# A cross-attention and ternary FFN kernel: a lead-in with longer DMA rows, the softmax exponential taken out of PSUM behind the transpose, and K widened straight from PSUM

### What is the reference?

```python
x = x + xattn(layernorm(x), ctx, Wq, Wkv, Wout)
x = x + ffn(layernorm(x), w_gate, w_up, w_down)

def xattn(q, latent_kv, Wq, Wkv, Wout):     # 16 heads of 16
    qp, kv = q @ Wq.T, latent_kv @ Wkv.T
    k, v = split(kv, 2)                      # both 256 wide
    scores = einsum('bhqd,bhkd->bhqk', qh, kh) / sqrt(16)
    attn = softmax(where(causal, scores, finfo.min))
    return einsum('bhqk,bhkd->bhqd', attn, vh) @ Wout.T
def qlinear(x, w):                           # ffn: qlinear(silu(gate) * up, w_down)
    wq = clip(round(w / (mean|w| + eps)), -1, 1)        # ternary weights
    xq = clip(round(x / s), -128, 127)                  # s = max|x| / 127 + eps, by token
    return (xq @ wq.T) * scales
```

### What was edited?

Eight things change.

- **Loads.** x comes in parts of 1, 2 and 4 tiles instead of 2, 2 and 3. The context is laid out so that two consecutive rows of a batch are one row of 512 bytes (they were rows of 256 bytes), with 28 partitions a load instead of 56. Wkv is laid out as 4 consecutive rows to a partition, 1 KB in one piece (it was 4 pieces of 256 bytes). ACT issues the two context loads ahead of Wq instead of behind it.
- **No doubling.** ACT's instruction that wrote Wkv twice side by side (`twice`, line 323) goes. PE makes the two copies itself, with ordinary products against the identity, 64 columns of output at a time (8 for Wkv, 4 for each half of the context). `wkvT` and `ctxT` become two jobs each, and DVE and ACT read one of each.
- **Only tile 0** of the first layer norm is done ahead by DVE (`DV = 1`, it was 2). Tile 1 goes through POOL.
- **Warming.** The further products without use are 3 and 1, they were 3 and 2.
- **K** of the first pair is widened by DVE from PSUM (2 x 448 elements). The rest of K of the first eight batches is widened from PSUM too: one half by DVE (1344 elements), the other by ACT (4 x 336 elements, `head_mask` as scale). The copy to kT and POOL's six widenings of these batches go.
- **Exponential.** The shifted scores, without the exponential, are transposed, and ACT takes the exponential in the reading of the two banks (it was a copy). ACT's instruction of 896 elements goes, in each of 8 slots. The Silu table is loaded after that of pair 7, in slot 8 instead of slot 7.
- **Readers.** ACT reads all of v, xT and woT; DVE read 6 of xT, half of v, and woT.
- **Order.** K of the second eight batches is made in slot 0 (it was slot 2), the slot's xT stands first.

```diff
-LN1_SLOTS = {-1: [2], 0: [3], 1: [4], 2: [5], 3: [6]}
+LN1_SLOTS = {-1: [1, 2], 0: [3], 1: [4], 2: [5], 3: [6]}
...
-WARM_MORE = {('wkvT', 0): 3, ('ctxT', 0): 2}
-X_PARTS = [(0, 2), (2, 4), (4, 7)]
+WARM_MORE = {('wkvT', 1): 3, ('ctxT', 0): 1}
+X_PARTS = [(0, 1), (1, 3), (3, 7)]
...
-ACT_LOADS = ['wkv0', 'wq0', 'ctx2', 'ctx3', 'tables', 'twice']
+ACT_LOADS = ['wkv0', 'ctx2', 'ctx3', 'wq0', 'tables']
...
-VECTOR_READS = [('ctxT', 0), ('xT', 1), ('xT', 2), ('xT', 3), ('xT', 4), ('xT', 5), ('xT', 6), ('k', 0, K_REST, (1,)),
-                ('k', 1, K_ALL, (1,)), ('v', 0), ('v', 1), ('woT', 0)]
+VECTOR_READS = [('wkvT', 1), ('ctxT', 0), ('k', 0, K_FIRST, (0, 1)), ('k', 0, K_REST, (1,)), ('k', 1, K_ALL, (1,))]
...
-WIDENINGS = {(-1, 'vector'): [(0, 0, 0)],
-             (-1, 'gpsimd'): [(0, 1, 0)],
-             (0, 'gpsimd'): [(0, 0, 1), (0, 1, 1)],
-             (1, 'gpsimd'): [(0, 0, 2), (0, 1, 2)],
-             (2, 'gpsimd'): [(1, 0, 0), (1, 1, 0)],
-             (3, 'gpsimd'): [(1, 0, 1), (1, 1, 1)]}
+WIDENINGS = {2: [(1, 0, 0), (1, 1, 0)],
+             3: [(1, 0, 1), (1, 1, 1)]}
...
-    DV = 2
+    DV = 1
...
-                eng.dma_start(ctx_sb[S * par:S * par + S, :, c, :],
-                              ctx_512[b0:2 * PJ * (c + 1):2, 0:S, :].rearrange("b k l -> k b l")).then_inc((ctx_in, ctx2_in)[c], 16)
...
-                eng.dma_start(wkv_in_sb[:, :, :], wkv.rearrange("(o p) c -> p o c", p=P)).then_inc(wkv_in, 16)
+                eng.dma_start(ctx_sb[S // 2 * i:S // 2 * i + S // 2, :, :],
+                              ctx_512[i::4, 0:S, :].rearrange("b (k e) l -> k b (e l)", e=2)).then_inc(ctx_in, 16)
...
+                eng.dma_start(wkv_sb[:, :, :], wkv.rearrange("(p o) c -> p o c", o=4)).then_inc(wkv_in, 16)
...
+                for h in range(RH):
+                    last = nc.scalar.activation(k_wide[:, i, hf, h, 2 * S * j0:2 * S * j1], bank[:, 0:2 * S * (j1 - j0)],
+                                                ACT.Copy, scale=head_mask[:, h:h + 1])
...
+                for hf in job[3]:
+                    last = nc.vector.tensor_tensor(k_wide[:, i, hf, :, 2 * S * j0:2 * S * j1],
...
-                last = copy(pT[:, i % 2, n0:n0 + 4 * 2 * S].rearrange("p (m b q) -> p m b q", m=4, b=2),
-                            bank[:, :].rearrange("p (m b q) -> p m b q", m=4, b=2)[:, :, :, 0:S])
+                last = nc.scalar.activation(pT[:, i % 2, n0:n0 + 4 * 2 * S].rearrange("p (m b q) -> p m b q", m=4, b=2),
+                                            bank[:, :].rearrange("p (m b q) -> p m b q", m=4, b=2)[:, :, :, 0:S], ACT.Exp)
...
-                    nc.scalar.activation(probs[:, u % R, :, 0:S], probs[:, u % R, :, 0:S],
-                                         ACT.Exp).then_inc(exp_ready, 1)
...
+                if u == NP - 1:
+                    load_tables(ACT.Silu)
```

More of the change, by code:

```diff
@@ L30 @@
 WARM_PRODUCTS = 9
[L31 to L32 removed]
+WARM_MORE = {('wkvT', 1): 3, ('ctxT', 0): 1}
+X_PARTS = [(0, 1), (1, 3), (3, 7)]
 SYNC_LOADS = ['x0', 'ctx0', 'ctx1', 'x1', 'x2', 'f0', 'wo0', 'f1', 'f2']
[L35 removed]
+ACT_LOADS = ['wkv0', 'ctx2', 'ctx3', 'wq0', 'tables']
 K_FIRST, K_REST, K_ALL = (0, 1), (1, 4), (0, 4)
[L41 to L42 removed]
+MISC_JOBS = {-1: [('wkvT', 0), ('wkvT', 1), ('ctxT', 0), ('wqT', 0), ('k', 0, K_FIRST, (0, 1)), ('xT', 0), ('q', 0, 1), ('ctxT', 1)],
+             0: [('xT', 1), ('k', 0, K_REST, (0,)), ('k', 1, K_ALL, (0,)), ('k', 0, K_REST, (1,)), ('k', 1, K_ALL, (1,)),
+                 ('q', 1, 2), ('v', 0), ('v', 2)],
              1: [('xT', 2), ('xT', 3), ('q', 2, 4)],
[L44 removed]
+             2: [('v', 1), ('v', 3)],
              3: [('woT', 0), ('xT', 4), ('xT', 5), ('q', 4, 6)],
@@ L284, in x_part, with widen @@
             return next(i for i, (a, b) in enumerate(X_PARTS) if a <= t < b)
[L286 to L295, removed]
+        def widen(eng, ops, c, hf, g):
+            j0, j1 = KEY_GROUPS[c][g]
+            cols = slice(2 * S * j0, 2 * S * j1)
+            n = 2 * S * (j1 - j0)
+            const(eng, "head_mask")
+            wait_read(eng, *[job for job in K_JOBS if job[1] == c and job[2][0] <= j0 < job[2][1] and hf in job[3]])
+            ops.tensor_tensor(k_wide[:, c, hf, :, cols], kT[:, c, hf, None, cols].to_broadcast([P, RH, n]),
+                              head_mask[:, 0:RH, None].to_broadcast([P, RH, n]),
+                              ALU.mult).then_inc(kw_ready[c][g], 1)
         x_v = x.rearrange("b s c -> (b s) c").rearrange("(t p) c -> p t c", p=P)
@@ L341, in read_misc @@
             if kind == "wkvT":
-                last = copy(wkvT[:, :], bank[:, :])
+                last = copy(wkvT[:, :].rearrange("l (p o) -> l o p", o=4)[:, 2 * i:2 * i + 2, :],
+                            bank[:, 0:2 * P].rearrange("l (o p) -> l o p", o=2))
             elif kind == "ctxT":
-                last = copy(ctxT[:, 0:KT], bank[:, 0:KT])
+                last = copy(ctxT[:, KT // 2 * i:KT // 2 * i + KT // 2].rearrange("l (k e) -> l e k", e=2),
+                            bank[:, 0:KT // 2].rearrange("l (e k) -> l e k", e=2))
+            elif kind == "k" and job in WIDE and reader(job) == "scalar":
+                const(eng, "head_mask")
+                (j0, j1), (hf,) = job[2:]
+                for h in range(RH):
+                    last = nc.scalar.activation(k_wide[:, i, hf, h, 2 * S * j0:2 * S * j1], bank[:, 0:2 * S * (j1 - j0)],
+                                                ACT.Copy, scale=head_mask[:, h:h + 1])
+            elif kind == "k" and job in WIDE:
+                const(eng, "head_mask")
+                (j0, j1), hfs = job[2:]
+                width = 2 * S * (j1 - j0)
+                for hf in job[3]:
+                    last = nc.vector.tensor_tensor(k_wide[:, i, hf, :, 2 * S * j0:2 * S * j1],
+                                                   bank[:, None, width * (hf - hfs[0]):width * (hf - hfs[0]) + width].to_broadcast([P, RH, width]),
+                                                   head_mask[:, 0:RH, None].to_broadcast([P, RH, width]), ALU.mult)
             elif kind == "k":
@@ L474, in _ @@
                                         ALU.pow).then_inc(rstd_first, 1)
-            widen(pool, nc.gpsimd, -1, "gpsimd")
             first_layer_norm(-1)
             def widen_k(s):
-                widen(pool, nc.gpsimd, s, "gpsimd")
+                for c, hf, g in WIDENINGS.get(s, []):
+                    widen(pool, nc.gpsimd, c, hf, g)
             def second_variance(s):
@@ L913, in write_values @@
                 assert misc_no[jobs[1]] == misc_no[jobs[0]] + 1
-                wait_read(pe, ("wkvT", 0), ("ctxT", 0))
+                wait_read(pe, ("wkvT", 0), ("wkvT", 1), ("ctxT", 0), ("ctxT", 1))
                 pe.wait_ge(pads_ready, 1)
@@ L936, in write_misc @@
                     const(pe, "ident")
-                    pe.wait_ge(wkv_ready, 1)
-                    for o in range(4):
-                        last = nc.tensor.transpose(bank[:, P * o:P * o + P],
-                                                   wkv_sb[:, o, :, :].rearrange("p e l -> p (e l)"), ident[:, :])
-                elif kind == "ctxT":
-                    pe.wait_ge(ctx_in, 32)
-                    pe.wait_ge(ctx2_in, 32)
-                    for j in range(PJ):
-                        last = nc.tensor.transpose(bank[:, 2 * S * j:2 * S * j + 2 * S], ctx_sb[:, j, :, :].rearrange("p c l -> p (c l)"),
-                                                   ident[0:2 * S, 0:2 * S])
+                    pe.wait_ge(wkv_in, 16)
+                    for o in range(2):
+                        for c in range(2):
+                            last = mm(bank[Q * c:Q * c + Q, P * o:P * o + P], wkv_sb[:, 2 * i + o, :], ident[:, :],
+                                      start=True, stop=True)
+                elif kind == "ctxT":
+                    pe.wait_ge(ctx_in, 64)
+                    for e in range(2):
+                        for c in range(2):
+                            last = mm(bank[Q * c:Q * c + Q, 2 * S * e:2 * S * e + 2 * S],
+                                      ctx_sb[:, 2 * c + i, L * e:L * e + L], ident[0:2 * S, 0:2 * S], start=True, stop=True)
                 elif kind == "k":
@@ L950, in write_misc @@
                     n = 2 * S * (j1 - j0)
-                    wait_read(pe, ("wkvT", 0), ("ctxT", 0))
+                    wait_read(pe, ("wkvT", 0), ("wkvT", 1), ("ctxT", 0), *[("ctxT", 1)] * (j1 > 2))
                     for k, hf in enumerate(hfs):
@@ L1004, in scores @@
                 wait_read(pe, *[job for job in Q_JOBS if job[1] == u])
+                wait_read(pe, *[job for job in WIDE if job[1] == c and job[2][0] <= j < job[2][1]])
                 for g, (j0, _) in enumerate(KEY_GROUPS[c]):
                     if j0 == j:
-                        pe.wait_ge(kw_ready[c][g], HALVES)
+                        pe.wait_ge(kw_ready[c][g], sum(cg == (c, g) for ws in WIDENINGS.values() for cg in [(w[0], w[2]) for w in ws]))
```

56 lines of the change are left out of this document (17 added, 39 removed).

### Where does the old version spend its time?

One profiled execution on the slowest core, in us unless ns is written; L12 is line 12 of the kernel. 1 busy time (PEld: TensorE's weight loads), 2 busy tenths in 40 slices (PEclk: granted clock), 3 DMA queues, 4 the chain that ended last, 5 costly groups with the idle time before them and its releaser, 6 DMA issues.

```text
span 99.1 us, 2411 instructions
## 1 busy us (share of the span) xinstructions
PE 81.9 (83%) x872; PEld 57.4 (58%) x872; DVE 72.4 (73%) x180; ACT 58.6 (59%) x98; POOL 56.9 (57%) x109
## 2 busy tenths in 40 slices
PE   4964968976989985999999998699938589998680
PEld 1323645744865874878696876585514256665460
DVE  4650243978995898189976999637899999999741
ACT  0730241363528794657979699964565496988520
POOL 5640064739930989879693982526165651786650
PEclk9997599999999999999999999999999999999999
DMA  2999998000000000000089451800000000011123
GB/s 35 286 285 353 350 362 320 13 0 0 0 0 7 0 3 3 7 0 0 0 60 161 99 119 25 187 0 0 0 7 0 0 0 0 3 53 53 60 82 130
DMA packets 12579, 7.59 MB, mean 77 GB/s; under 512 B 7960, under 2 KB 12312, under 8 KB 12568
## 3 DMA queue, kind: packets, MB, share of 16 engines
q1 hardware_dynamic: 11292, 6.93, 26.1%
q10 hardware_dynamic: 1276, 0.51, 2.0%
HBM read 4.95 MB, written 0.92 MB: 59 GB/s over the span
## 4 chain that ended last, share of the span: by engine, by line
DVE 41%; PE 37%; issue 7%; DMA 6%; POOL 2%; ACTq 2%; ACT 1%; POOLq 0%; DVEq 0%
PE bank L902 21%; DVE amax L820 9%; DVE h_sb L813 7%; PE sc L902 7%; DMA ctx_sb<-in_ctx_dram 6%; DVE probs L724 4%; PE bank L1031 4%; DVE v_wide L655 3%; PE bank L1055 2%; DVE asum L708 2%; DVE mx L715 2%; DVE xnT L656 2%; DVE attn L739 2%; DVE s_tok L827 1%; DVE x_sb L755 1%
## 5 line engine op out<-in xcount | busy, mean ns | idle before, releaser
L293 POOL TENSOR_TENSOR k_wide<-kT,head_mask 128x896 f32<-128x896 f32 (+1 forms) x9 | 13.2, 1481 | 12.0 <-ACT kT L557 12.0
L902 PE MATMUL sc<-wT,xqT 128*128 128x512 bf16 x56 | 13.9, 380 | 3.4 <-DVE h_sb L813 3.4
L306 POOL TENSOR_SCALAR wf_sb<-h_sb,r_tok 128x512 f32<-128x512 f32 x13 | 9.1, 714 | 10.5 <-DVE r_tok L834 10.5
L612 ACT ACTIVATE wf_sb<-sc,s_out 128x512 f32<-128x512 f32 x14 | 9.6, 689 | 7.5 <-PE sc L902 5.1
L715 DVE TENSOR_REDUCE mx<-sc 128x16 f32<-128x896 f32 x8 | 8.7, 1090 | 3.6 <-PE sc L902 3.4
L813 DVE SCALAR_TENSOR_TENSOR h_sb<-sc,s_out,wf_sb 128x512 f32<-128x512 f32 x14 | 9.9, 740 | 1.1 <-ACT wf_sb L612 1.1
L902 PEld LDWEIGHTS sc<-wT,xqT 128*128 128x128 bf16 x56 | 5.0, 98 | 9.2 <-DVE h_sb L813 5.1
L567 ACT ACTIVATE probs<-probs 128x896 f32<-128x896 f32 x8 | 7.6, 952 | 4.2 <-DVE probs L724 3.8
L902 PEld LDWEIGHTS bank<-v_wide,pT 128*64 128x64 f32 x256 | 8.1, 138 | 2.3 <-issue 2.3
L902 PE MATMUL bank<-xnT,wqT 128*128 128x224 f32 (+1 forms) x40 | 7.4, 329 | 2.1 <-DVE xnT L656 1.5
L902 PE MATMUL bank<-v_wide,pT 128*64 128x34 f32 x256 | 9.0, 225 | 0.0
(11 more groups left out here) (108 smaller groups left out, 167.9 us busy)
## 6 DMA issues: line engine op xcount, KB each, us to landing
wf_sb<-in_L_ffn_w_gate_dram SPq DMA_DIRECT2D x1, 1024.0 KB, 9.0
wf_sb<-in_L_ffn_w_up_dram SPq DMA_DIRECT2D x1, 1024.0 KB, 11.1
wf_sb<-in_L_ffn_w_down_dram SPq DMA_DIRECT2D x1, 1024.0 KB, 12.6
out_dram<-k_wide SPq DMA_DIRECT2D x7, 128.0 KB, 1.7
x_sb<-in_x_dram SPq DMA_DIRECT2D x2, 256.0 KB, 4.4
x_sb<-in_x_dram SPq DMA_DIRECT2D x1, 384.0 KB, 6.5
wq_sb<-in_L_xattn_Wq_dram ACTq DMA_DIRECT2D x1, 256.0 KB, 4.5
wo_sb<-in_L_xattn_Wout_dram SPq DMA_DIRECT2D x1, 256.0 KB, 9.2
```

The costliest lines, as they stand in the source:

```text
L293: ops.tensor_tensor(k_wide[:, c, hf, :, cols], kT[:, c, hf, None, cols].to_broadcast([P, RH, n]), head_mask[:, 0:RH, None].to_broadcast([P ...
L306: ops.tensor_scalar(h_int[:, t % 2, c, :], h_sb[:, t % 3, GC * c:GC * c + GC], r_tok[:, 1, t:t + 1], CODED, ALU.mult, ALU.add).then_inc(hi ...
L612: nc.scalar.activation(g_sb[:, t % 2, GC * c:GC * c + GC], SC[:, j % 4, :], ACT.Silu, scale=s_out[:, 0, t:t + 1]).then_inc(silu_ready, 1)
L902: return nc.tensor.matmul(*a, **k)
```

### How long did it take before?

| | |
|---|---|
| timed, median of 3 runs | 98.36 us (98.3 to 98.38) |
| profiled execution, span from first to last instruction | 99.1 us |
| PE busy | 81.9 us (83%) |
| DVE busy | 72.4 us (73%) |
| ACT busy | 58.6 us (59%) |
| POOL busy | 56.9 us (57%) |
| first scores start | 15.16 us |
| scores of pairs 1, 2, 3 and 4 start | 20.70, 27.05, 33.97, 42.64 us |
| first product of the FFN starts | 67.27 us |

### Faster or slower?

The kernel now needs 1.4% less time.

The changed kernel takes 97.0 us in the median of 4 runs (96.67 to 97.4), the kernel before 98.33 (98.16 to 98.38). The ratio is 0.9859, 95% interval 0.983 to 0.9887: 1.4 us faster. The forecast was 97.0.

A forecast was written before the change was run, and what follows sets the result against it. Bound: context load in the lead-in, mostly PE in slots 0 to 7, DVE in the FFN. Gains 1.1 + 0.2 + 0.15 = 1.4 us took 98.36 to 97.0; own range 95.9 to 97.8, 80% range 95.4 to 99.0.

The forecast's parts named there:

- The base: Whole kernel: 1.4 us off the profile's 99.1 gives 97.7; timed median 0.7 below, so 98.36 becomes 97.0.
- the 3.8 us that I gave to the lead-in: Lead-in: scores of pair 0 at 11.35, not 15.16; 1.8 from earlier ctxT, 1.6 from the clock.
- Slots 0 to 3 give most of it back: Slots 0 to 3: the lead of 3.8 us shrinks to 1.1 at the scores of pair 4 (41.5 against 42.64).
- K's four products: Slot 0: K products on PE added up as 0.7 + 0.93 + 0.7 + 0.93 us.
- the wait for POOL: Slot 0: PE waits 0.5 us, from 12.5 to 13.0, for POOL's xn_sb of tile 1.
- ACT's rows of readings: ACT, V through second xnT, holds PE's queries: 18.7 to 23.1 in slot 1, 29.65 to 37.4 in slots 2 and 3.
- The lead-in's parts: Lead-in: paired Wkv 1.1 us, half context 0.5, no context wait, Wq on time (late costs 1.0), no clock fall.
- The exponential: Slots 0 to 3: removed exponential (0.96 a slot) not on the chain; its replacement (1.3 of V, 0.8 of xT) is.
- Slots 4 to 8: After pair 4: gains of 0.2 us in slot 4 and 0.15 in slot 7.
- The Silu table: Slot 8: load (1.28, with its use 1.5 us) hidden with 0.25 to spare; otherwise 1.5 on the path.
- rivals 2 and 3: 2: context not earlier, 100.3 us, 13 in 100. 3: products do not overlap or Wq late, 98.1, 12 in 100.
- Rival 1: Lead-in's gain passes in full, ACT's chains in slots 1 and 3 being shorter: 94.6 us, 10 in 100.

The follow-up runs named there:

- b_exp: The kernel before with the moved exponential alone (exponential in ACT's reading of the banks, Silu table in slot 8): 98.13 us, ratio 0.9986.
- b_again: The repeat: the kernel before, unchanged, profiled once more; 98.13 us, ratio 1.0002.
- a_noexp: The changed kernel with the exponential put back ahead of the transpose: 98.88 us in the one execution without clock fall, 100.2 to 100.7 in five others.
- a_vdve: The changed kernel with half of V read by DVE in slot 0 as well as slot 2 (banks 0 and 1): 96.77 us, ratio 0.9823.
- a_readers: The changed kernel with the readers of before (DVE reads xT of tiles 1 to 6, half of V and woT): 98.31 us, ratio 0.9966.
- a_kslot2: The changed kernel with K of the second eight batches made in slot 2 again, ahead of V: 97.98 us, ratio 0.9946.

### Why was the prediction right, and where it was wrong?

**The base, wrong.** "In the profile 99.1 becomes 97.7; the timed median lies 0.7 below the profile, so 98.36 becomes 97.0." I took the stages of one execution and moved the sum by 0.7. The repeat shows that the first profile was 2.3 us longer than its own, all of it ahead of the scores of pair 0: 1.6 by the clock, 0.7 by the context. Of the 3.8 us that I gave to the lead-in, these 2.3 are not there in most of the timed runs, and 0.6 more are missing because the scores of pair 0 start at 11.96 and not at 11.35. Against the repeat the lead-in gained 0.9 (12.88 to 11.96), of two executions. The two timed comparisons give 0.5 (put into before) and 0.3 (taken out of the changed kernel).

**"Slots 0 to 3 give most of it back", wrong.** I added up 30.15 us from pair 0 to pair 4; the changed kernel took 27.32, before 27.50. They give nothing back. The 2.8 us too many are 1.1 in slot 0, 0.3 in slot 1 and 1.4 in slots 2 and 3.

In slot 0, K's four products take 1.87 us and not 3.26. I had added them up from the 1.39 of two products on the same row half, though the same prediction argues for Wkv that products on different parts of the array run at a time; here the two row halves do. That is 1.4 too much, and the wait for POOL is 0.5 too much. Against it stand the 0.9 us that PE waits for ACT's widening.

In slots 1 to 3 it is ACT's rows of readings. I had summed durations, but in the trace one begins before the last has ended. From the start of V (28.63) to the end of the second xnT (35.19) it was 6.56 us in slots 2 and 3, and 7.6 by my sum; in slot 1 it was 3.9 against 4.4. (The terms of the longer row add up to 37.2, where I wrote 37.4; that slip is another 0.2.)

These two errors were of nearly the same size and opposite sign, 2.3 and 0.6 in the lead-in against 2.8 behind it, and so the number came out. That is luck.

**Where the 1.4 us come from.** The runs give 0.3 to 0.5 to the lead-in and 1.0 to the later parts together. The traces agree in the main: from the scores of pair 0 to the end both profiles of before take 83.9 us, the changed kernel 83.3, and with the old lead-in 83.05.

**The lead-in's parts, right.** Wkv 1.09 (1.1 forecast), half of the context 0.60 (0.5), Wq's wait 0.48 (none forecast, 1.0 as the bound), no fall of the clock, scores of pair 0 0.6 later than forecast. The eight half-width products took 1.09 us where the four transposes before took 0.63, and not the 2.2 of pairs that don't overlap. The Trainium skill (TensorEngine Tiling (Array Packing), Restrictions) says that column tiling gives up the transpose mode for FP32 input, and under Key Properties that tiles work in parallel. The trace agrees with the second; how much of the 1.09 is the first, no run shows.

**The exponential, right in place.** It was not on the chain in slots 0 to 3 (0.14 us alone, not measurable), and ACT's row of V, pT and xnT took its place. What I had not worked out is that it is what pays for this row: with the exponential back the kernel takes 98.9, and 100.2 to 100.7 where the clock fell. K moved out of slot 2 is worth about 0.9 us, V given wholly to ACT costs 1.05 in slot 2.

**Slots 4 to 8, right.** Forecast 0.35 less from pair 4 to the FFN, measured 0.46 (24.18 against 24.64). The Silu table is hidden.

**Rivals.** The context on time, and no pair of products apart: rivals 2 and 3 did not happen. Rival 1 is nearer to what happened than its 10 in 100: ACT's chains were shorter than I had added them up, and the lead-in's gain did pass in full. But PE still waits for ACT (1.05 and 1.18 us for the xnT of slots 1 and 3), and the gain is 0.3 to 0.9 and not 3.8.

### What carries over to other kernels?

A profile is one execution. Hold its span against the timed runs by way of executions that have both numbers, before any sum is made on it; here time less span was 1.7 to 1.9 us in all, and the first profile did not fit it. Look at its granted clock too. Work taken off an engine that is not on the chain is worth nothing by itself and can be what allows the next change, so parts are to be tried alone and taken out alone: the exponential gave 0.1 us one way and 1.9 the other (that one of a single execution). When readings move to one engine, look for the engine that stands idle beside it at that place only: one V reading on DVE gave 1.05 us in slot 2, and a second one in slot 0 gave nothing more and seems to have lost 0.5.

### What did the runs show of the hardware?

- **The granted clock falls in some executions and not in others, and a gap on PE does not decide it.** With PE idle for 2.18 us in the lead-in it fell from 2.4 to 1.2 GHz in the first profile of before; with 2.17 us (b_exp) and 1.66 us (b_again) it did not. In slot 1 it fell in the profiled executions of all three kernels whose waits there are longer than those of the changed kernel: 0.73 and 1.05 us (a_noexp), 1.75 and 0.56 (a_vdve), 1.75 and 0.61 (a_readers), against 0.38 and 1.05. And in the profile of a_kslot2 it was at 1.2 GHz from 10.8 to 14.2 us, though the lead-in is that of the changed kernel, and the last gaps on PE ahead of the fall are 0.49 and 0.52 us, as long as in the changed kernel (0.48 and 0.52):

```profile
8.05 0.66 PE L948 MATMUL bank<-ident,wq_sb 128*128 128x128 f32 x4 [0.49 <-DMA wq_sb<-in_L_xattn_Wq_dram]
...
10.22 1.47 PE L889 MATMUL bank<-xnT,wqT 128*128 128x112 f32 x8 [0.52 <-issue]
11.62 1.02 PE L889 MATMUL bank<-ident,ctx_sb 112*64 112x112 f32 x8
```

- **How often it falls.** With the old lead-in it fell in 21 of 106 executions, on one chip in 8 of 18 of the kernel before and on another in 1 of 29. With the new lead-in and no longer wait in slot 1 it fell in 3 of 51, and with the longer waits in slot 1 in 15 of 26. So the new lead-in seems to make it rarer. That is not shown: the kernels were not spread evenly over the chips. An execution with a mean granted clock of 0.98 took 1.2 to 2.7 us more than the middle of the others of its kernel.
- **The first products on PE take longer in some executions.** Wkv's eight products took 1.09 us in five of the ten profiles with the new lead-in and 1.25 to 1.98 us in the other five, all with a granted clock of 1.00 in the rows. The nine products without use ahead of them took 3.5 to 4.0 us, the three behind them, of the same shape, 0.8. The Trainium skill (TensorE: Matmul & The Clock Gate, Part 1) says that how many products run at the lower clock at the start of a kernel varies from run to run. The durations agree with it; the rows of the granted clock do not show it.
- **Products of 64 rows on the two row halves overlap** when they follow each other: four products (two of 336 and two of 448 columns) in 1.87 us, or 2.10 in the other order, where in the kernel before two of 336 on the same half took 1.39 and two of 448 took 1.77:

```profile
29.87 1.77 PE L902 MATMUL bank<-ctxT,wkvT 64*128 64x448 f32 x4
```

- **DMA rows of 512 bytes (context) and 1 KB (Wkv) instead of 256 bytes:** the packets of ACT's queue went from 1276 to 668 for the same 0.51 MB, and the context was there at 6.8 or before, in whichever place of the queue. The first part of x is smaller as well, so how much the rows alone give is not shown.
